# Layer 0 after the first layer 1 product in chunk 2, w0 in three loads with its sums on GpSimd

### Which function is being tuned?

```python
def _cin(x, Ws, bs):
    B, F, D = x.shape
    h = x
    for i, (W, b) in enumerate(zip(Ws, bs)):
        O = W.shape[0]
        H = h.shape[1]
        z = jnp.einsum('bhd,bmd,ohm->bod', h, x, W.reshape(O, H, F))
        z = jax.nn.relu(z + b[None, :, None])
        if i < n_layers - 1:
            half = O // 2
            h, direct = (z[:, :half, :], z[:, half:, :])
        else:
            direct = z
        directs.append(direct)
    return jnp.sum(jnp.concatenate(directs, axis=1), axis=-1)
```

### Which lines change?

ACT copies the fields of chunk 3 in chunk 2 and no longer in chunk 1, and chunk 2 takes its granule 1 ahead of granule 0 on every engine, as chunk 1 did. w0 comes in three loads, the third (the stacked tiles and the small columns) behind the rest of chunk 0's near tiles. POOL adds the two layouts of w0, where DVE did, and ACT's wait for w0 ahead of its first activation is gone. One idle product of PE less stands in the opening.

```diff
+LATE_LAYER0 = (1, 2)
-IDLE_PRODUCTS = ((13, 0, 2, 0), (0, 0, 0, 0))
+IDLE_PRODUCTS = ((12, 0, 2, 0), (0, 0, 0, 0))
...
-        return (1, 0, 2, 3, 4) if i == 1 else tuple(range(i == last, GRANULES))
+        return (1, 0, 2, 3, 4) if i in LATE_LAYER0 else tuple(range(i == last, GRANULES))
...
             load_w0(0, 0, 2 * P * 2)
-            load_w0(1, 2 * P * 2, 2 * P * T0 + SMALL)
+            load_w0(1, 2 * P * 2, 2 * P * GROUP)
             load_near_part(0, NEAR + 2, NEAR_TILES, xn_loaded[0])
+            load_w0(2, 2 * P * GROUP, 2 * P * T0 + SMALL)
...
+                if i == 0:
+                    pe.wait_ge(w0_summed, 3)
                 pe.wait_ge(stack_prod_ready, 1)
...
-            def sum_w0(part, some):
-                dve.wait_ge(w0_loaded[part], 16)
-                dve.tensor_tensor(w0a[:, some, :], w0a[:, some, :], w0s[:, some, 1, :], ALU.add).then_inc(w0_summed, 1)
-
...
-                    if i == 0 and t == 1:
-                        sum_w0(0, slice(0, 2))
-                        sum_w0(1, slice(2, T0))
...
-                    if 0 < i < last:
+                    if 0 < i < last and i not in LATE_LAYER0:
                         layer0(i)
                     layer1(i, 1)
                     layer1_d(i, 1)
+                    if i in LATE_LAYER0:
+                        layer0(i)
                     layer1(i, 2)
...
         def _(pool):
+            for part, some in enumerate((slice(0, 2), slice(2, GROUP), slice(GROUP, T0))):
+                pool.wait_ge(w0_loaded[part], 16)
+                pool.tensor_tensor(w0a[:, some, :], w0a[:, some, :], w0s[:, some, 1, :], ALU.add).then_inc(w0_summed, 1)
...
-            act.wait_ge(w0_loaded[1], 16)
             leave_hidden0(0)
...
-                    act.wait_ge(w0_summed, 2)
+                    act.wait_ge(w0_summed, 3)
...
                     make_hi_d(i, 2)
-                    if i + 2 <= last:
-                        copy_fields(i + 2)
                     make_hi(i, 3)
...
-                    if 0 < i < last:
+                    if 0 < i < last and i not in LATE_LAYER0:
                         make_hi(i, 0)
                     make_hi(i, 1)
                     make_hi_d(i, 1)
+                    if i in LATE_LAYER0:
+                        copy_fields(i + 1)
+                        make_hi(i, 0)
                     make_hi(i, 2)
```

More of the change, by code:

```diff
@@ L153, in cin_kernel @@
         zeros_ready = sem("zeros_ready")
-        w0_loaded = [sem(f"w0_loaded{part}") for part in range(2)]
+        w0_loaded = [sem(f"w0_loaded{part}") for part in range(3)]
         w1_loaded = [sem(f"w1_loaded{half}") for half in range(2)]
@@ L694, in _ @@
                     make_hi_d(i, 2)
-                    if i + 2 <= last:
-                        copy_fields(i + 2)
                     make_hi(i, 3)
                     make_hi_d(i, 3)
-                    if i < last:
-                        leave_hidden0(i + 1)
+                    leave_hidden0(i + 1)
                     make_hi(i, 4)
```

### What did one profiled run look like?

One profiled execution on the slowest core, in us unless ns is written; L12 is line 12 of the kernel. 1 busy time (PEld: TensorE's weight loads), 2 busy tenths in 40 slices (PEclk: granted clock), 3 DMA queues, 4 the chain that ended last, 5 costly groups with the idle time before them and its releaser, 6 DMA issues.

```text
span 508.8 us, 6043 instructions
## 1 busy us (share of the span) xinstructions
PE 499.6 (98%) x1982; PEld 362.2 (71%) x1982; DVE 477.1 (94%) x440; ACT 395.8 (78%) x477; POOL 480.0 (94%) x167
## 2 busy tenths in 40 slices
PE   8999999999999999999999999999999999999996
PEld 6456777777777777777777777777777777777774
DVE  3889999999999999999999999999999999999882
ACT  0768887969778797887969788796987879788861
POOL 0698999999999999999999999999999999999992
PEclk9999999999999999999999999999999999999998
DMA  8998898798898978898788889879889898897600
GB/s 307 416 378 324 339 339 318 277 324 319 288 354 287 325 303 302 331 323 334 287 323 290 300 336 346 310 264 321 325 289 351 304 316 303 310 329 289 232 15 22
DMA packets 23646, 153.32 MB, mean 301 GB/s; under 512 B 2688, under 2 KB 4864, under 8 KB 7488
## 3 DMA queue, kind: packets, MB, share of 16 engines
q1 hardware_dynamic: 23616, 152.94, 81.7%
HBM read 152.67 MB, written 0.26 MB: 301 GB/s over the span
## 4 chain that ended last, share of the span: by engine, by line
PE 89%; DMA 6%; ACT 1%; POOL 1%; SPq 1%; DVE 1%; issue 0%; DVEq 0%; ACTq 0%
PE acc L289 20%; PE acc L306 18%; PE acc L294 18%; PE acc L295 17%; PE acc L300 4%; PE acc L299 4%; PE acc L302 4%; DMA xo<-in_x_other 3%; PE u L343 3%; DMA xn<-in_x_near 2%; POOL lo L586 1%; PE acc L368 1%; ACT hi L596 1%; DVE prod L410 0%; SPq L228 0%
## 5 line engine op out<-in xcount | busy, mean ns | idle before, releaser
L586 POOL TENSOR_TENSOR lo<-prod,hi 128x1536 fp32r<-128x1536 f32 (+2 forms) x158 | 474.0, 3114 | 3.2 <-ACT hi L596 3.2
L596 ACT ACTIVATE hi<-prod 128x1536 fp32r<-128x1536 f32 (+2 forms) x158 | 205.8, 1303 | 37.8 <-DVE prod L410 36.7
L294 PE MATMUL acc<-hi,w_hi 128*128 128x512 f32 x407 | 211.5, 520 | 0.0
L410 DVE TENSOR_TENSOR prod<-xo,h 128x1536 f32<-128x1536 f32 (+1 forms) x96 | 186.1, 1938 | 2.0 <-PE acc L306 0.9
L295 PE MATMUL acc<-hi,w_lo 128*128 128x512 f32 x407 | 159.7, 392 | 0.0
L306 PE MATMUL acc<-lo,w_hi 128*128 128x512 f32 x407 | 119.3, 392 | 2.0 <-POOL lo L586 2.0
L294 PEld LDWEIGHTS acc<-hi,w_hi 128*128 128x128 f32 x407 | 76.4, 188 | 42.9 <-issue 25.2
L295 PEld LDWEIGHTS acc<-hi,w_lo 128*128 128x128 f32 x407 | 76.6, 188 | 42.2 <-issue 30.5
L289 PE MATMUL acc<-prod,w1s 128*128 128x512 f32 x204 | 104.3, 596 | 0.8 <-POOL w_lo L580 0.5
L306 PEld LDWEIGHTS acc<-lo,w_hi 128*128 128x128 f32 x407 | 76.2, 188 | 20.1 <-POOL lo L586 3.3
L410 DVE TENSOR_TENSOR prod<-xn,shared 128x2048 f32<-128x2048 f32 x30 | 68.3, 2278 | 1.7 <-issue 1.7
(11 more groups left out here) (54 smaller groups left out, 323.6 us busy)
## 6 DMA issues: line engine op xcount, KB each, us to landing
xo<-in_x_other SPq DMA_DIRECT2D x96, 1024.0 KB, 5.2
xn<-in_x_near SPq DMA_DIRECT2D x30, 1280.0 KB, 5.5
xp<-in_x_pair SPq DMA_DIRECT2D x15, 384.0 KB, 8.0
xt<-in_x_cols SPq DMA_DIRECT2D x16, 128.0 KB, 7.8
xn<-in_x_near SPq DMA_DIRECT2D x2, 768.0 KB, 6.7
xn<-in_x_near SPq DMA_DIRECT2D x2, 512.0 KB, 7.2
w1s<-in_w SPq DMA_DIRECT2D x2, 512.0 KB, 11.2
w_small<-in_w SPq DMA_DIRECT2D x1, 547.5 KB, 5.5
```

The costliest lines, as they stand in the source:

```text
L294: pe.matmul(acc[:, :], w_hi[t], hi[j][:, t, :], start=False, stop=False)
L410: dve.tensor_tensor(prod[:, place(j), 0:whole, :], fields[:, 0:whole, :], by.unsqueeze(1).broadcast_to([P, whole, CHUNK]), ALU.mult).then_ ...
L586: pool.tensor_tensor(lo[j][:, some, :], prod[:, place(j), some, :], hi[j][:, some, :].bitcast(F32), ALU.subtract).then_inc(lo_ready, 1)
L596: act.activation(hi[j][:, some, :], prod[:, place(j), some, :], ACT.Copy).then_inc(hi_ready, 1)
```

### How long did it take before?

| what | kernel before |
|---|---|
| median of 3 runs | 510.6 us (510.46 to 510.61) |
| the profiled execution's own time | 510.65 us |
| its span in the trace | 508.8 us |
| PE busy | 499.6 us (98%) |
| POOL busy | 480.0 us (94%) |
| DVE busy | 477.1 us (94%) |
| ACT busy | 395.8 us (78%) |
| mean granted clock of PE | 0.997 |
| DMA over the span | 153.32 MB, mean 301 GB/s |
| idle time of PE from 36 to 70 us that the waits put on POOL's `lo` | 1.3 us |
| idle time of PE from 70 to 490 us, by waits | none |

### What did the forecast say?

TensorE is busy throughout from about 66 us; before that, loads landing at 22.8 and 40.0 us set the order. Opening nothing, 1.3 us saved against a new 1.8 us wait: 0.2 to 0.7 us more, 510.9 us, between 509.3 and 511.9.

### What happened to the run time?

New time over old: 1.0068, so slower.

The kernel became slower: 514.05 us median of 6 runs (513.74 to 515.13) against 510.56 us of the kernel before (6 runs). The ratio is 1.0068, with a 95% interval of 1.0055 to 1.0082.

The account below looks back on a forecast made before the run.

Parts of the forecast that it names:

- nothing counted for the opening: Opening: products come up to a microsecond earlier, but the forecast entered no gain or loss for it.
- a sum for chunk 2: Chunk 2: new wait of about 1.8 us outweighs 1.3 saved, POOL some 0.7 later; sum 0.2 to 0.7 us more.
- the opening gains nothing: Opening: chunk 0's last product still waits for a load ending at 22.8 us, despite losing the 1.28 us table load.
- ScalarE's wait of 2.58 us for chunk 3's near tiles: Chunk 1: this wait goes, and TensorE's waits of 1.03 and 0.31 us for POOL with it, 1.3 us at most.
- VectorE waits in chunk 2 for the copy: Chunk 2: copy done about 47.5 us, VectorE free at 46; TensorE's low part comes late, a wait of about 1.8 us.
- The other side: Chunk 2: VectorE doesn't wait for the copy, new wait under 0.3 us, 1.3 us kept: 509.2 us; chance of faster 0.24.

### Why was the prediction wrong?

It forecast 510.9 us, between 509.3 and 511.9, and most likely no change beyond 0.2%. Measured were 514.05 us, 3.5 us more than before. Two causes, shown apart by undoing each. The larger, 2.0 to 2.3 us, is the new place of a copy in chunk 2: VectorE multiplies layer 0 of the next chunk (granule 0) from fields that ScalarE copies for it, and the change put that copy behind other work of ScalarE. The other, 1.1 to 1.5 us, is a collision in chunk 1 of VectorE with GpSimd (POOL in the profile), which the new opening brought about, that is w0 in three loads, its sums on GpSimd and ScalarE's wait for w0 gone. With chunk 2 put back, the subtraction that collided moved to POOL and the rest of the change kept, the kernel took 510.6 us, the time of before within 0.1%. So two steps of the prediction failed: nothing counted for the opening, and a sum for chunk 2 that was too small.

- That the opening gains nothing, since chunk 0's last product still waits for a load. This held for VectorE: the load ended at 22.7 us (22.8 before), and the opening without the collision measured 510.6 us.
- That nothing need be counted for the opening. This step failed. A gain that stops at a load on VectorE's way doesn't stop on POOL's: POOL was about 1 us ahead in chunk 1, and its subtraction for a low part (a product less its rounded value), of 2.39 us, started before VectorE's 32x256 subtraction of w0's rows and not after it. The subtraction took 1.87 instead of 0.47 us. TensorE, which came 1.1 us sooner, waited 2.86 instead of 0.47 us for the low part that VectorE made behind it, which put it 1.3 us behind, and then ran 3.6 us at a granted clock of 0.53, which cost 1.6 us more. Some of it came back at the end of chunk 1, where the later TensorE no longer waits for POOL; 1.8 us were left with the opening alone (512.08 us).
- That ScalarE's wait of 2.58 us for chunk 3's near tiles goes, and with it TensorE's 1.03 and 0.31 us for POOL. This held: none of these waits stands in the trace after.
- That VectorE waits in chunk 2 for the copy behind the operations with which ScalarE takes finished results out of the accumulators (its leave operations), done at about 47.5 us. The mechanism was right: with chunk 2's part of the change alone on the kernel before, VectorE waited 1.96 us for a copy that started at 47.57 us, and TensorE waited 2.15 us, where 1.8 were forecast. With the copy moved forward both waits went, and 2.05 us came back (512.94 to 510.89 us).
- That all of chunk 2 adds up to 0.2 to 0.7 us. This step failed too: the sum was too small, with 2.2 us measured for chunk 2's part alone. From the traces, TensorE was 0.8 us behind at granule 2 of chunk 2 (56.85 us against 55.87, less 0.14 for a later start; some 0.3 of it from VectorE's subtraction in chunk 1, which took 0.76 there), 0.4 more after POOL's later low part, and 0.8 more at granule 0 of chunk 3: 2.0 us. The last term was missing. VectorE's lost 2 us run on through its stacked product to ScalarE's leave of the previous result, and TensorE waits 0.74 us for that.
- The other side, 509.2 us if VectorE doesn't wait for the copy, was too hopeful as well, and lay below the lower end of the range that was stated, 509.3. With that wait gone the kernel took 510.89 us, since the saved time ended at chunk 4's near tiles, for which ScalarE waited 3.11 us, and TensorE lost 1.58 us behind it at granule 0 of chunk 3.

### What carries over to other kernels?

When two or three engines are all above 90% busy, follow a wait that a change moves until its engine has caught up, not only to the first reader: here a 2 us wait of VectorE came back a chunk later as 0.74 us on TensorE. An engine that runs ahead of its old place changes which of two operations starts first, so list the short operations of VectorE with both inputs in SBUF that would fall beside a long one of GpSimd: here 0.47 us became 1.87. And put a copy that another engine waits for ahead of work that nobody waits for soon; moving one instruction gave back 2.05 us of the loss.

### What did the hardware show?

A subtraction of 32x256 on VectorE with both inputs in SBUF didn't share with POOL's running operation but ended 0.27 to 0.29 us after it each time. From the timelines of five kernels (us; in the rows "before" and "before, with chunk 2's part" POOL's operation is its 128x384 subtraction of w0, in the others a low part of granule 1):

| kernel | POOL's operation ends | subtraction starts | takes | ends after POOL's |
|---|---|---|---|---|
| before | 31.77 | 31.57 | 0.47 | 0.27 |
| changed | 33.06 | 31.48 | 1.87 | 0.29 |
| changed, chunk 2 put back | 33.59 | 31.98 | 1.89 | 0.28 |
| before, with chunk 2's part | 32.20 | 31.72 | 0.76 | 0.28 |
| changed, POOL's operation cut in two | 32.30 | 31.80 | 0.77 | 0.27 |

The Trainium skill, "SBUF — State Buffer", section "Who interferes with whom", states that "A DVE instruction with two SBUF inputs contends with a GpSimd instruction that reads SBUF". Of two such instructions, the Trainium skill says on that page under "Summary: rules for kernel authors", the second one to issue "fully blocks until the first finishes". These rows agree: the longer the POOL operation had still to run, the longer the subtraction took, and even the 0.47 us of the kernel before contain 0.20 us of it. POOL's low part that started while the subtraction still ran took 2.62 us in the kernel before, against 2.39 us in the changed one, where it came first. VectorE's subtractions of the same stretch with one input in PSUM took 0.68 to 0.69 us beside POOL in all of these traces.

TensorE's granted clock fell to its lower level, 1.2 GHz, after waits of 2.83 and 2.86 us, and stayed there until about 40.0 us; after waits of 2.14, 2.15 and 2.17 us the records show 1.00. In the two traces where it fell, the work behind the wait took 5.35 and 5.59 us, and 3.98 us in the kernel before: 1.4 and 1.6 us on top of the wait. That the wait brought the clock down is read from these five places; no run tested it by itself.
